# Paged attention layer: the high part of the keys made by ScalarE, three heads ahead, instead of by GpSimd

## The edit

GpSimd's `tensor_scalar` that rounds the keys to `k_hi` is gone, with its waits. ACT makes the same tile with a copy: for units 0, 1 and 2 before its first step, and then, in the step of unit n, that of unit n+3, right behind the exponential of unit n and ahead of the copy of the attention output. The waits of the copy are those that GpSimd had. ACT's last 16 units are now written out instead of looped.

```diff
--- before.py
+++ after.py
@@ -721,7 +721,20 @@
 
         @block.scalar
         def _(act):
+            def split_k_hi(u):
+                par, h, p4 = (u.j // HK) % 2, u.j % HK, u.slot(NS)
+                if h == 0:
+                    wait(act, k_in[par], trips(u) * (16 * PLACES))
+                wait(act, s_done, u.n(-3))
+                wait(act, klo_done, u.n(-3))
+                nc.scalar.copy(k_hi[:, p4, :].rearrange("p (n c) -> p n c", c=PSIZE),
+                               k_raw[:, par, :, h * PSIZE:(h + 1) * PSIZE]).then_inc(khi_done, 1)
+
             def step(u):
+                if u.static() and u.n() == 0:
+                    split_k_hi(u)
+                    split_k_hi(u.back(-1))
+                    split_k_hi(u.back(-2))
                 v = u.back(3)
                 if v.within(UNITS):
                     wait(act, pt_done, v.n(1))
@@ -739,6 +752,8 @@
                     nc.scalar.activation(prob[:, quad2(u), head(u), :], score[:, u.slot(2), :], ACT.Exp,
                                          bias=nbias[:, u.slot(NS):u.slot(NS) + 1], scale=q_scale[:, bass.ds(u.n(), 1)],
                                          accum_out=total[:, u.slot(NS):u.slot(NS) + 1]).then_inc(exp_done, 1)
+                if u.within(UNITS - 3):
+                    split_k_hi(u.back(-3))
                 w = u.back(4)
                 if w.within(UNITS) and head(w) == QUAD - 1:
                     par, h, g2 = (w.j // HK) % 2, w.j % HK, quad2(w)
@@ -755,18 +770,11 @@
                     else:
                         nc.scalar.copy(o_out[:, (QUAD - KEPT) * P:], OP[:, g2, :]).then_inc(o_evac, 1)
 
-            run(act, step, 4)
+            run(act, step, 4, straight_end=True)
 
         @block.gpsimd
         def _(pool):
             def step(u):
-                if u.within(UNITS):
-                    par, h, p4 = (u.j // HK) % 2, u.j % HK, u.slot(NS)
-
-                    landed = [(k_in[par], trips(u) * (16 * PLACES))] if h == 0 else []
-                    waits(pool, pool_passed, landed + [(s_done, u.n(-3)), (klo_done, u.n(-3))])
-                    nc.gpsimd.tensor_scalar(k_hi[:, p4, :].rearrange("p (n c) -> p n c", c=PSIZE),
-                                            k_raw[:, par, :, h * PSIZE:(h + 1) * PSIZE], 1.0, 1.0, ALU.mult, ALU.mult).then_inc(khi_done, 1)
                 x = u.back(GATHER_LAG)
                 if x.within(UNITS - HK) and x.j % HK in (0,) + GATHER_AT:
                     h, par = x.j % HK, (x.j // HK + 1) % 2
```

## The program it belongs to

```python
q, k, v = x @ Wq.T, x @ Wk.T, x @ Wv.T        # 32 query heads, 8 key heads, 128 wide
q, k = rope(rmsnorm(q, q_norm_w), pos), rope(rmsnorm(k, k_norm_w), pos)
k_all = concat(k_cache[block_table], k)        # 16 pages of 32 keys, and 32 new keys: 544
v_all = concat(v_cache[block_table], v)
scores = q @ k_all.T * SCALE                   # 4 query heads share one key head
scores = where(valid, scores, -1e30)
o = softmax(scores) @ v_all
x = x + o @ Wo.T
out = x + einsum('bct,bcd->bdt', x, W[condition])
```

## The kernel as it stood

| | before |
|---|---|
| median of 3 runs | 1217.2 us (1216.67 to 1217.29) |
| profiled execution, its own time | 1215.53 us |
| its span in the profile | 1213.6 us |
| DVE, TensorE, ACT, GpSimd busy in 600 to 700 us | 96.6, 91.3, 58.6, 61.8 us of 100 |
| granted TensorE clock in 600 to 700 us | 1.00 of full speed |
| `k_hi` on GpSimd (L768), mean of 256 | 0.881 us |
| mask on DVE (L855), mean in 500 to 900 us, one in eight units | 0.482 us |

### One profiled run, no edit

How to read it: one execution, slowest core, us unless ns; L and a number is a source line. 1 busy time by engine, 2 the same in 40 slices (tenths; PEclk the granted TensorE clock), 3 DMA queues, 4 the chain that set the end, 5 groups by cost and what they waited for, 6 DMA issues and landing times. The chain is left out here.

```text
span 1213.6 us, 27530 instructions
## 1 busy us (share of the span) xinstructions
PE 1118.9 (92%) x7440; PEld 997.3 (82%) x7440; DVE 1031.6 (85%) x2274; ACT 572.6 (47%) x1241; POOL 661.3 (54%) x727
## 2 busy tenths in 40 slices
PE   7988999999779989999899999999999899999998
PEld 5866888888679888888888888888888888888885
DVE  6399988888799999999999999999999997455455
ACT  4344555555445655565655555555556565000000
POOL 0277988889846656565566665566565562000000
PEclk9999999999989999999999999999999999999999
DMA  6655343332556867868777786777868671555331
GB/s 233 218 159 155 114 145 124 117 117 84 165 184 228 269 233 259 270 227 269 224 262 258 234 279 229 258 241 251 277 215 274 225 239 62 165 156 156 111 97 69
DMA packets 197561, 238.19 MB, mean 196 GB/s; under 512 B 18323, under 2 KB 162195, under 8 KB 196116
## 3 DMA queue, kind: packets, MB, share of 16 engines
q1 hardware_dynamic: 177554, 170.51, 44.0%
q0 software_dynamic: 18432, 67.12, 15.9%
q10 hardware_dynamic: 1538, 0.13, 0.1%
HBM read 197.84 MB, written 39.85 MB: 196 GB/s over the span
## 5 line engine op out<-in xcount | busy, mean ns | idle before, releaser
L739 ACT ACTIVATE prob<-score,nbias,q_scale 128x544 f32<-128x544 f32 x256 | 215.4, 842 | 289.4 <-DVE nbias L873 289.4
L710 PE MATMUL outT<-pT,v_raw 128*128 128x128 f32 x2048 | 270.6, 275 | 0.3 <-DMA v_raw<-in_v_c,row_now 0.3
L710 PEld LDWEIGHTS outT<-pT,v_raw 128*128 128x128 f32 x2048 | 248.7, 192 | 0.8 <-DMA v_raw<-in_v_c,row_now 0.8
L845 DVE TENSOR_TENSOR k_lo<-k_raw,k_hi 128x544 fp32r<-128x544 f32 x256 | 236.6, 924 | 1.0
L768 POOL TENSOR_SCALAR k_hi<-k_raw 128x544 fp32r<-128x544 f32 x256 | 223.0, 881 | 15.5 <-PE scores L686 9.4
L693 PE MATMUL probsT<-ident,prob 128*128 128x128 f32 x1024 | 158.7, 278 | 59.7 <-ACT pT L729 59.3
L860 DVE CUSTOM_DVE_ANT_0 score<-scores,mask 128x544 f32<-128x544 f32 x256 | 182.8, 714 | 8.1 <-DVE mask L855 6.7
L693 PEld LDWEIGHTS probsT<-ident,prob 128*128 128x128 f32 x1024 | 112.1, 141 | 86.0 <-issue 52.0
L684 PE MATMUL scores<-k_hi,q_hi 128*128 128x272 f32 x512 | 170.2, 332 | 9.5 <-DVE q_lo L832 4.7
L165 POOL DMA_INDIRECT v_raw<-in_v_c,row_now x128 | 154.2, 1205 | 37.7 <-issue 25.7
L461 POOL TENSOR_TENSOR o_raw<-o_raw,v_raw 128x256 f32<-128x256 f32 x160 | 142.5, 911 | 28.2 <-ACT o_raw L419 27.6
(11 more groups left out here) (106 smaller groups left out, 1987.6 us busy)
## 6 DMA issues: line engine op xcount, KB each, us to landing
k_raw<-in_kT SPq DMA_DIRECT2D x512, 128.0 KB
kq_fresh<-o_raw SPq DMA_DIRECT2D x80, 256.0 KB, 2.3
q_raw<-kq_fresh SPq DMA_DIRECT2D x32, 512.0 KB
heads_out<-o_out SPq DMA_DIRECT2D x32, 384.0 KB
o_raw<-heads_out SPq DMA_DIRECT2D x6, 2048.0 KB, 9.4
wo_raw<-in_w_all SPq DMA_DIRECT2D x11, 1024.0 KB, 5.6
wo_raw<-in_woT SPq DMA_DIRECT2D x8, 1024.0 KB, 11.6
v_fresh_all<-o_raw SPq DMA_DIRECT2D x16, 256.0 KB, 2.5
```

Source lines behind the costliest of these rows:

```text
L710: mm = nc.tensor.matmul(out, v_raw[:, par, c, hd], pT[:, w.slot(2), c * P:(c + 1) * P], start=(head(w) == 0 and c == 0), stop=False, skip_ ...
L739: nc.scalar.activation(prob[:, quad2(u), head(u), :], score[:, u.slot(2), :], ACT.Exp, bias=nbias[:, u.slot(NS):u.slot(NS) + 1], scale=q_s ...
L845: nc.vector.tensor_tensor(k_lo[:, p4, :].rearrange("p (n c) -> p n c", c=PSIZE), k_raw[:, par, :, h * PSIZE:(h + 1) * PSIZE], k_hi[:, p4, ...
```

## Measured

Run time went up by 14.2%.

| | before | after |
|---|---|---|
| median, runs of one comparison | 1217.24 us (4 runs) | 1390.63 us (4 runs, 1389.99 to 1390.9) |
| ratio to before, 95% interval | | 1.142 (1.140 to 1.144) |
| span in the profile | 1213.6 us | 1388.8 us |
| DVE, TensorE, ACT, GpSimd busy in 600 to 700 us | 96.6, 91.3, 58.6, 61.8 us | 70.2, 75.8, 62.1, 21.0 us |
| granted TensorE clock there | 1.00 | 1.00 |

A forecast was written before the change was run, and what follows sets the result against it. A ring over DVE and ACT bounds attention: 3.34 us plus 0.09 for the mask is 3.43 a head against 2.68; 256 heads lose 192 us, 1217 + 192 = 1409 us, range 1360 to 1460.

The forecast's parts named there:

- the ring: In attention, each head passes k_lo, score, reciprocal, nbias, exponential and copy one after another across DVE and ACT: 3.43 us against 2.68.
- the mask: DVE's mask step between k_lo and score, once in eight heads, adds about 0.09 us.
- Three heads ahead: ACT's copy made three heads ahead leaves no slack, because DVE runs that far ahead of the exponential.
- The part from `k_lo` to the instruction behind the exponential: From k_lo's start to the start of ACT's next instruction after the exponential: 2.76 us before, less 0.14 for nbias.
- The copy with its hand-over to DVE: ACT's copy of 544 columns, 0.60 us from 0.56 for 512, plus 0.12, the gap from nbias to exponential.
- the relief of DVE: Taking k_hi off GpSimd shrinks DVE's own work by about 0.2 us a head, but buys only idle time.
- The other side: ACT's copy slips in early, the ring does not bind, k_lo saves 0.2 us: near 1166 us; chance of faster 0.04.

## Looking back

### Why the prediction was right: the ring, and the size of each of its terms

**The main cause.** In the attention stage the copy that makes the high part of the keys three heads ahead was placed behind the exponential on ACT. This closed a ring over ACT and DVE: exponential of head n, copy for head n+3, `k_lo` of head n+3, score and `nbias` of head n+1, exponential of head n+1. One turn takes 3.29 us and advances one head. With the mask, counted over 400 us, that is 3.36 us a head against 2.68 before, and 256 heads give the 173 us by which the kernel became slower (1217 to 1391). With the copy moved in front of the exponential, all else the same, the kernel took 1139 us; with the copy behind the exponential but four heads ahead, 1151 us; with the high part made on GpSimd again and nothing but a wait for that exponential added, 1476 us. So the order costs the time, and neither ACT's work nor the engine does.

**That the ring would bind: right.** The prediction derived it from the order of the instructions in the code. Its trace before already held the sign: ACT idled 166 us in 400 for `nbias`, so the exponential followed DVE closely, and whatever was put behind it would follow DVE as closely. "Three heads ahead" sounds like slack. But DVE forms the `nbias` of head n only after the `k_lo` of head n+2, and what it needs next is the high part of head n+3: a copy three ahead, on an engine that has just waited for that `nbias`, is wanted at once.

**The size: 1409 forecast, 1391 measured.** The part from `k_lo` to the instruction behind the exponential was put at 2.62 us and measured 2.63. The copy with its hand-over to DVE was put at 0.72, as 0.60 for 544 columns and 0.12 for the hand-over, and took 0.66 from start to start: 0.63 for the copy, and `k_lo` started 0.03 us after its end. The gap from DVE to ACT was taken for the gap from ACT to DVE. The mask was put at 0.09 and cost 0.09: a turn with it took 4.00 us instead of 3.29, once in eight. The copy's 0.06 too much, less the 0.01 the other way, is 0.05 us a head, or 13 of the 18 us that were too much; the rest no row assigns, and it may lie in the ends of the stage, where the steady pace doesn't hold.

**That the relief of DVE would buy nothing: right in this kernel.** `k_lo` fell from 927 to 726 ns once GpSimd no longer made `k_hi` beside it, and DVE's busy share in the steady stretch fell from 97% to 70%; the difference stood in front of `k_lo` as a wait. The 927 ns are a mean of two kinds. In the kernel before, from 500 to 900 us, the 75 `k_lo` that ran while GpSimd made a `k_hi` took 1.13 us on average, and the others 0.71 to 0.72, also beside a gather of values. One of the first kind, beside two `k_hi` in a row (x2):

```profile
705.61 1.44 POOL L768 TENSOR_SCALAR k_hi<-k_raw 128x544 fp32r<-128x544 f32 x2
...
706.47 1.15 DVE L845 TENSOR_TENSOR k_lo<-k_raw,k_hi 128x544 fp32r<-128x544 f32 x1
```

With the high part on GpSimd again and the wait added, so that the two run one after the other, `k_lo` took 725 ns. The Trainium skill, "GPSIMD Engine Reference", section "Specifications", says that GpSimd shares its interfaces to SBUF with VectorE, and that instructions with two SBUF inputs are among those that contend; the trace of the kernel before agrees, with 1.13 against 0.72 us for such an instruction.

**The other side was priced too small.** The prediction said that a ring that doesn't bind would leave 1166 us, from 0.2 us a head saved on `k_lo`. With the copy in front of the exponential, where the ring doesn't bind, the kernel took 1139 us, 2.38 us a head, 0.30 less than before. Three of DVE's means fell: `k_lo` by 0.21 (927 to 718 ns), the normalisation (the division by the sum) by 0.05 (560 to 508) and `nbias` by 0.04 (202 to 160), together 0.30. The prediction counted the first alone. Two rows of the kernel before, 500 to 900 us, and the `nbias` of the kernel with the copy in front of the exponential:

```profile
L877 DVE TENSOR_SCALAR prob<-prob,rtotal 128x512 f32<-128x512 f32 x149 | 83.4, 560 | 0.0
...
L873 DVE TENSOR_TENSOR nbias<-top_s,q_nscale 128x1 f32<-128x1 f32 x149 | 30.0, 202 | 9.3
```

```profile
L881 DVE TENSOR_TENSOR nbias<-top_s,q_nscale 128x1 f32<-128x1 f32 x168 | 26.9, 160 | 10.4
```

That these three are the whole gain is a reading of the sums; TensorE at 99% busy in that kernel would set about the same pace, and no run parts the two.

**What an average of busy time hides.** ACT was 59% busy before, and the copy's 0.63 us fit into its idle time with room to spare: with the copy in front of the exponential ACT is at 88%, and the kernel is the fastest of all. The Trainium skill, "Perfetto Trace Analysis", section "Optimizing Scalar/DVE Operations", says that moving some work to ScalarE may make sense when DVE is saturated, and warns that moving it between GpSimd and DVE might not help as they share a port. It speaks of DVE's work; here the work was GpSimd's, and DVE gained only because GpSimd's operation no longer ran beside its own. With that difference, the kernel at 1139 us agrees with the advice, and the one at 1391 us, with the same copy on the same engine, does not. The idle time has to be at the right place in the order.

### What to carry to other kernels

Before moving work to an engine with idle time, write down what the instruction ahead of the new place waits for, and follow the new result forward: if the chain comes back to that wait, add up one turn and divide it by the number of units that it advances. If the quotient is above the present time of a unit, expect the move to cost the difference, however idle the engine is; here it was 3.38 against 2.68 us. The cure was cheap here: one more unit of distance, which the buffers allowed (1151 us), or the new work in front of the wait instead of behind it (1139 us).

### What the runs showed of the hardware that was not expected

In the run that made the high part on GpSimd as before and only added the wait for the exponential (1476 us), TensorE's granted clock fell again and again, though the engine was 78 to 81% busy in the steady stretches, more than the 74 to 76% in the kernel after, whose clock stayed at 1.00. Busy times of that run in stretches of 2 us: the stretch, its length, the busy time of TensorE's matmuls, its weight loads, DVE, ACT and GpSimd with the number of instructions, then the granted clock, the DMA share and GB/s. Above them stand three lines of GpSimd and one of TensorE from the timeline.

```profile
710.77 0.65 POOL L768 TENSOR_SCALAR k_hi<-k_raw 128x544 fp32r<-128x544 f32 x1 [2.82 <-ACT prob L739]
...
711.69 1.47 POOL L165 DMA_INDIRECT v_raw<-in_v_c,row_now  x1 [0.27 <-issue]
...
713.19 0.58 POOL L785 TENSOR_TENSOR prob_fresh<-prob,rtotal 128x128 f32<-128x128 f32 x1
...
713.82 0.33 PE L698 MATMUL freshT<-ident,prob_fresh 128*128 128x128 f32 x1 [2.00 <-POOL prob_fresh L785]
```

```profile
704.00:706.00 2.00, 2.00 (x20) 2.00 (x19) 1.68 (x6) 0.00 (x0) 0.22 (x1) 1.00 0.48 197
706.00:708.00 2.00, 2.00 (x19) 1.91 (x17) 0.80 (x3) 1.89 (x4) 0.79 (x2) 1.00 0.12 33
...
710.00:712.00 2.00, 0.99 (x7) 0.56 (x6) 1.07 (x2) 1.05 (x3) 0.96 (x2) 1.00 0.20 80
712.00:714.00 2.00, 0.18 (x2) 0.18 (x3) 1.45 (x6) 0.76 (x2) 1.74 (x2) 1.00 0.35 43
714.00:716.00 2.00, 2.00 (x11) 2.00 (x11) 0.95 (x2) 0.81 (x4) 0.64 (x1) 0.53 0.94 352
716.00:718.00 2.00, 2.00 (x12) 2.00 (x12) 1.05 (x5) 1.07 (x3) 0.04 (x1) 0.62 1.01 354
718.00:720.00 2.00, 2.00 (x20) 2.00 (x19) 1.36 (x4) 0.45 (x1) 1.78 (x2) 1.00 1.13 363
```

TensorE worked 1.17 of the 4 us from 710 to 714. For the last 2.00 us of its idle time it waited for GpSimd's scaling of the new keys' probabilities, which stood behind the waiting `k_hi` and then behind a gather of values. Then the clock was 0.53 to 0.62 for 4 us, mostly the lower of its two levels (1.2 GHz), while the engine, now with work piled up, showed as fully busy. Part of the higher busy share is thus the slower clock itself: from 500 to 900 us a matmul with the values took 315 ns on average in that run, against 275 in the kernel after. In the kernel after, TensorE's waits for the transposed probabilities were at most 1.6 us each in the steady stretch, and the clock stayed up.

The hand-overs differ by direction: in the kernel after, DVE's `k_lo` started 0.03 us after the recorded end of ACT's copy, but ACT's exponential 0.12 us after the end of `nbias`. In the run with only the wait added, `k_lo` also started 0.03 us after the end of GpSimd's operation.
